# Attention weights times values: one piece of 512 columns in the two steps about each eviction

## What was changed

In the steps with `s % BT` of 0 and 1 (the step in which the eviction comes due, and the one after it), `weigh` is called once, in the second half step, behind that half step's scores, with all 512 columns. All other steps keep a piece of 256 columns in each half step. The last step of the last group keeps its two pieces.

```diff
             def weigh(G, par, s, part):
 
                 half, st = s // BT, s % BT
-                if part == 0:
+                if part != 1:
                     if s == 0:
                         pe.wait_ge(vg_ready, G + 1)
                     if st == 0:
                         wait(pe, o_evac, G * 2 + half)
                     pe.wait_ge(probs_ready, G * ENTRIES + (entry(s, HG - 1) + 1))
-                cols = slice(part * 256, (part + 1) * 256)
+
+                cols = slice(0, 512) if part is None else slice(part * 256, (part + 1) * 256)
                 for k in range(HG):
                     m = nc.tensor.matmul(obank[32 * k:32 * k + 32, cols], v_g[:, par, st, k, :],
-                                         probs[:, slot(G, s), k, cols], start=(st == 0 and part == 0),
+                                         probs[:, slot(G, s), k, cols], start=(st == 0 and part != 1),
                                          stop=(st == BT - 1), skip_group_check=True)
-                if part == 1:
+                if part != 0:
                     m.then_inc(pv_done, 1)
...
-                        if s % BT == 1:
-
-                            for piece in range(2 * part):
-                                weigh(G, par, s - 1, piece)
-                        elif s > 0:
-                            weigh(G, par, s - 1, part)
-                        elif not first:
-                            weigh(G - 1, 1 - par, STEPS - 1, part)
+                        if s % BT < 2:
+
+                            if part == 1 and s > 0:
+                                weigh(G, par, s - 1, None)
+                            elif part == 1 and not first:
+                                weigh(G - 1, 1 - par, STEPS - 1, None)
+                        else:
+                            weigh(G, par, s - 1, part)
```

## What the kernel has to compute

```python
def _L0_attn_ref(x, W_qkv, b_qkv, W_out, b_out):
    ...
    att = jnp.einsum('bthd,bshd->bhts', q, k) / math.sqrt(hs)
    att_prob = jax.nn.softmax(att, axis=-1)
    att_v = jnp.einsum('bhts,bshd->bthd', att_prob, v)
    att_v = att_v.reshape(B, T, C)
    return att_v @ W_out.T + b_out
...
def _L0_ffn_ref(x, w_gate, w_up, w_down):
    ...
    gate = fp4_linear(x, w_gate)
    y = fp4_linear(x, w_up)
    h = jax.nn.silu(gate) * y
    return fp4_linear(h, w_down)
x = L0_attn_x
xn = _layernorm(x, axis=-1)
x = x + _L0_attn_ref(xn, ...) + _L0_ffn_ref(xn, ...)
```

## The kernel as it stood

| what | value |
|---|---|
| median of three runs | 856.79 us |
| the profiled execution's own time | 850.0 us |
| its span in the trace | 848.2 us |
| mean granted TensorE clock | 0.942 of full speed |
| PE busy | 762.2 us (90%) |
| DVE busy | 748.1 us (88%) |
| ACT busy | 641.5 us (76%) |
| values on PE (L1044), 4,096 records of 256 columns | 325.8 us |
| maxima on DVE (L692), 512 reductions | 593.0 us |
| exponentials on ACT (L867), 1,024 | 545.6 us |

### One profiled run, no edit

The page is one execution under the profiler, slowest core; times in us unless marked ns, Lnnn a source line. Parts: engine busy times, 40 slices in busy tenths (PEclk is TensorE's granted clock), DMA queues, the critical chain, the costliest instruction groups (busy, mean ns, idle before and its releaser), DMA issues.

```text
span 848.2 us, 19756 instructions
## 1 busy us (share of the span) xinstructions
PE 762.2 (90%) x6813; PEld 262.5 (31%) x6813; DVE 748.1 (88%) x893; ACT 641.5 (76%) x1246; POOL 170.3 (20%) x226
## 2 busy tenths in 40 slices
PE   2688877999999999989998999899979998999996
PEld 1344530223332233223322333233323332333343
DVE  7889889999999799979997999799979998999552
ACT  2556530699988798879887988698968887999862
POOL 4100014021412141214121412141214121410100
PEclk9699985799999899999998999899989999999998
DMA  5154440202021102020202020202020202020461
GB/s 146 53 137 169 132 142 2 40 15 54 17 54 27 45 18 54 19 53 17 54 20 52 17 54 18 54 18 54 16 55 17 54 16 55 17 54 16 98 157 48
DMA packets 53076, 45.37 MB, mean 53 GB/s; under 512 B 19920, under 2 KB 41824, under 8 KB 52960
## 3 DMA queue, kind: packets, MB, share of 16 engines
q1 hardware_dynamic: 52960, 43.84, 20.3%
HBM read 20.20 MB, written 23.58 MB: 52 GB/s over the span
## 4 chain that ended last, share of the span: by engine, by line
DVE 55%; PE 36%; issue 3%; DMA 3%; ACT 1%; SPq 1%; POOL 0%; DVEq 0%; ACTq 0%; POOLq 0%
DVE mx L692 44%; PE obank L1044 13%; PE mxbank L982 13%; PE bank L1011 3%; PE bank L1029 2%; PE mxbank L957 2%; PE mxbank L959 2%; DVE amax_h L616 1%; DVE late L578 1%; DMA rden_dram<-rden 1%; DMA x_all<-in_x 1%; PE bank L1026 1%; DVE v_all L596 1%; PE bank L949 1%; DMA out_y<-h_all 1%
## 5 line engine op out<-in xcount | busy, mean ns | idle before, releaser
L692 DVE TENSOR_REDUCE mx<-mxbank 128x1 f32<-128x1024 f32 x512 | 593.0, 1214 | 46.4 <-PE mxbank L982 45.8
L867 ACT ACTIVATE probs<-bank 128x512 f32<-128x512 f32 x1024 | 545.6, 598 | 105.0 <-PE bank L1011 90.0
L982 PE MATMUL mxbank<-kst,qst 48*128 48x512 bf16 x1024 | 325.9, 401 | 38.5 <-issue 20.8
L1044 PE MATMUL obank<-probs,v_g 128*32 128x256 f32 x4096 | 325.8, 396 | 0.0
L1011 PE MATMUL bank<-qst,kst 51*128 51x512 bf16 x1024 | 323.3, 392 | 0.9 <-ACT probs L867 0.7
L1044 PEld LDWEIGHTS obank<-probs,v_g 128*32 128x32 f32 x4096 | 84.7, 109 | 189.9 <-issue 118.0
L982 PEld LDWEIGHTS mxbank<-kst,qst 48*128 48x128 bf16 x1024 | 64.2, 95 | 255.2 <-DVE mx L692 174.4
L1011 PEld LDWEIGHTS bank<-qst,kst 51*128 51x128 bf16 x1024 | 69.5, 94 | 27.6 <-ACT probs L867 23.2
L448 POOL TENSOR_TENSOR mrow<-mxT,zero 128x32 bf16<-128x32 f32 x32 | 8.0, 251 | 246.4 <-DVE mxT L700 246.4
L219 POOL TENSOR_TENSOR late<-h_all,amax_h 128x1408 f32<-128x1408 f32 x8 | 20.7, 2589 | 152.1 <-DVE amax_h L630 152.1
L414 POOL TENSOR_TENSOR late<-late 128x1408 f32<-128x1408 f32 x8 | 25.3, 3166 | 60.6 <-DVE late L226 60.6
(11 more groups left out here) (102 smaller groups left out, 444.2 us busy)
## 6 DMA issues: line engine op xcount, KB each, us to landing
stacks_dram<-qk_p SPq DMA_DIRECT2D x96, 128.0 KB
o_dram<-o_e SPq DMA_DIRECT2D x30, 256.0 KB, 2.1
qst<-stacks_dram SPq DMA_DIRECT2D x32, 192.0 KB, 3.7
kst<-stacks_dram SPq DMA_DIRECT2D x32, 192.0 KB, 4.5
x_all<-in_x SPq DMA_DIRECT2D x4, 512.0 KB, 5.9
out_y<-h_all SPq DMA_DIRECT2D x8, 256.0 KB, 2.4
rowmax_dram<-mrow SPq DMA_DIRECT2D x96, 8.0 KB
late<-o_dram SPq DMA_DIRECT2D x3, 512.0 KB, 5.3
```

Source lines behind the costliest of these rows:

```text
L692: nc.vector.tensor_reduce(mx[:, half, col:col + 1], mxbank[n % 2][:, :], AX_X, ALU.max).then_inc(max_read, 1)
L867: nc.scalar.activation(probs[:, slot(G, s), ORDER[j], :], bank[e % 3][:, :], ACT.Exp, scale=SCALE).then_inc(probs_ready, 1)
L982: m = nc.tensor.matmul(mxbank[n % 2][:, s * 512:(s + 1) * 512], qst[64 * p:64 * p + KROWS, par, half, i, t * P:(t + 1) * P], kst[64 * p:64 ...
L1044: m = nc.tensor.matmul(obank[32 * k:32 * k + 32, cols], v_g[:, par, st, k, :], probs[:, slot(G, s), k, cols], start=(st == 0 and part == 0 ...
```

## A guess before measuring

Three engines were taken as nearly level, with a chain of waits through VectorE and TensorE. Full-clock savings mostly vanish in waits; about 1.0 us saved after the jumps takes 856.79 us to 855.7 us, range 852.5 to 858.8 us.

## Measured

Change in run time: +1.6%.

The changed kernel takes 870.25 us (median), the kernel before 856.18 us beside it: the ratio is 1.0161, with an interval from 1.0126 to 1.0196, so it is slower by 1.6%. The profiled execution has a span of 866.6 us, 18.4 us more than the 848.2 us of before. The three engines do the same work: PE is busy for 763.6 us (762.2 before), DVE for 750.1 us (748.1), ACT for 642.5 us (641.5).

The account below looks back on a forecast made before the run.

Parts of the forecast that it names:

- the gap at the loop's jump: At the loop's jump back: TensorE stands 3.5 us, six times; length left unchanged, a quarter microsecond either way each, 1.5 us.
- Sizes inside the loop: Merged value pieces: one of 512 columns takes 1.00 us at full clock, 1.87 instead of 2.02 us at half clock.
- The forecast that gathering the values costs nothing: Step ahead of eviction: 0.14 us saved 32 times, at most 4.5 us, mostly becomes longer TensorE wait for VectorE (slack 0.25 us).
- The prediction's way to slower: Values gathered at step's end push next maxima 0.18 us beyond slack, 31 times, 5.6 us: 862.4 us; slower by over 0.2%: 0.19.

## Looking back

### Why the prediction was wrong

The prediction was 855.7 us in a range from 852.5 to 858.8 us, no change to speak of; the kernel came to 870.25 us, 14.1 us more than the 856.18 us of the kernel before beside it.

**The step that failed: the gap at the loop's jump was left as it was.** The prediction saw six gaps of TensorE of 3.5 us at the jump back, left their length unchanged but for a quarter of a microsecond each, 1.5 us in all, and did not ask what they are. The change adds a second gap of 3.0 to 3.8 us to each of the six jumps: TensorE's waits for nothing that the profile shows go from 20.8 to 37.1 us, 16.3 us more, against 14.1 us more in the median. (The second gaps come to 19.6 us; the first ones are 3.3 us shorter in sum.) TensorE also runs longer at the half granted clock, 47.8 us between the first and the last jump instead of 34.1 us. The second gap is the main cause, and it has nothing to do with what the values do inside the loop. The gaps are fetches of instructions, with a 16 KB instruction transfer in each. The change also takes 48 instructions out of group 0, ahead of the loop; that brings the loop's first instruction to within 11 instructions of the end of the piece in which it is fetched, so that after the jump TensorE runs four matmuls and waits for the next piece. With group 0 alone changed, and the loop untouched, the kernel took 871.71 us against 853.78 us, with the same two gaps at each jump. With the whole change and 12 idle instructions put ahead of the loop it took 844.26 us against 853.78 us, without any such gap.

**The shorter loop was worth more than the prediction gave to the whole change.** The change makes the loop 128 instructions shorter. The prediction doesn't speak of it, and so put it at nothing. With its first instruction (its head) well placed the shorter loop isn't fetched again at all: with group 0 left as before, the loop changed and its head therefore where it was, no gap was left, the 16 KB instruction transfers fell from 70 to 16, and the kernel took 843.77 us against 853.78 us. With the order of before kept, and only the two pieces that already stood together made one, the loop is 64 instructions shorter and it took 837.25 us against 855.93 us: 18.7 us less with no work moved.

**Sizes inside the loop were right.** One piece of 512 columns was put at 1.00 us at the full clock and took 0.99 us; at half the clock it was put at 1.87 us and took 1.86 us.

**The forecast that gathering the values costs nothing fails where there are no gaps.** In the step ahead of the eviction one piece of 512 columns was to save 0.14 us against two of 256, and these were to lengthen TensorE's wait for VectorE in the next step. That wait shrank instead, from 31 times and 7.8 us to 17 times and 4.2 us, and 15 waits for ScalarE to free a score bank (3.2 us) came in its place, where there had been one (0.7 us). In two kernels without gaps, on the same chip, the gathered order took 845.13 us and the old one 837.25 us. The prediction's way to slower, that these values fill the time in which TensorE waits for ScalarE, was priced at 5.6 us: near that size, though no run shows that it works by that wait. With two gaps at each jump no such price is seen: with group 0 alone changed, and so the old order in the loop, the kernel is as slow (871.71 us) as the changed kernel (870.25 us), though its loop is also the longer one, with 40.7 us of gaps instead of 37.1 us. So the order is not the cause of the measured outcome.

What stays open: what the 7.9 us between the two orders are made of. It is not TensorE's waits for ScalarE and VectorE, which between 250 and 870 us come to 18.4 us with the gathered order and to 18.9 us with the old one. Nor is it the mean granted clock alone: at 0.942 one run of the old order took 840.93 us, and one of the gathered order (without gaps, group 0 left as before, on another chip) 846.50 us; at 0.950 and 0.951 the times were 842.61 us gathered (12 idle instructions ahead of the loop, on that other chip) and 836.51 us in the old order. In the profiled executions TensorE ran at the half granted clock between the first and the last jump for 34.1 us with the gathered order and for 17.1 us with the old one, but for 13.7 us in the gathered order with 12 idle instructions ahead of the loop. And no run had the gathered order with one gap at every jump, the case that the prediction was about: with 157 idle instructions at the start the gap came at three of six jumps (851.5 us against 855.63 us).

### What to carry to other kernels

When TensorE stands still at a hardware loop's jump for no reason that the profile shows, look for instruction transfers in that stretch, and count the instructions of the loop and of what lies ahead of it: an edit ahead of the loop can move the time by 2%, and one inside it can be judged only with the loop's first instruction (its head) at an equally good place. A loop short enough to stay with the engine came with 18.7 us less of 856 us here, more than the 7.9 us that lay between the two orders of its values. Before an edit is thrown away or kept, run it once more with a few idle instructions ahead of the loop; here 12 of them were the difference between 870 and 844 us.

### What the hardware showed that was not expected

- From a jump to the next instruction of TensorE 3.4 to 3.9 us pass in the changed kernel, in three parts: the 16 KB transfer of instructions starts 0.9 to 1.1 us after the jump and takes 0.9 to 1.5 us, and TensorE goes on 1.4 to 1.5 us after it has landed. Where the loop stays with the engine, 0.3 us pass. The transfer of the next piece of instructions begins only once TensorE runs again: it began 1.2 to 1.6 us after TensorE had resumed, and the first instruction of that piece ran 4.1 to 4.6 us after TensorE had resumed. About that much work would have to stand between the loop's head and the end of its piece to hide this (an estimate from these jumps); the 11 instructions of the changed kernel lasted 0.6 to 0.8 us.
- A loop of 1,693 or 1,757 instructions stayed with TensorE over all six jumps in four kernels, with no 16 KB transfer in it. One of 1,821 never did, nor did the 1,693 of the changed kernel with the head 11 instructions ahead of its piece's end; with the head some 110 ahead (an estimate) a loop of 1,693 did at three jumps of six. The Trainium skill, page "Runtime: NRT & Kernel Launch", section "Instruction fetch mechanics", gives TensorE room for 2,048 instructions, in pieces of 256. By that figure a loop that touches seven pieces always stayed, and one that touches eight did not always: an estimate, as if one of the eight is given up for the piece behind the loop's end. The same section of the Trainium skill says that a jump outside a window of two pieces forces a fetch and that crossing a piece's border is mostly hidden. The gaps at the jumps agree with the first, but the runs without gaps, of some seven pieces, show that the window is wider on TensorE; and behind a jump the border cost 3.0 to 3.8 us.
- Where TensorE's gap went, ScalarE's own jump became the next to be seen. Timeline of the changed kernel with 117 idle waits at its start, which moved the loop's head by 59 instructions (no gap, 845.13 us), about a jump. L1013 is the line of the scores, L1011 in the changed kernel:

```profile
448.27 2.06 ACT L867 ACTIVATE probs<-bank 128x512 f32<-128x512 f32 x4 [2.16 <-PE bank L1013]
448.92 0.60 PE L1013 MATMUL bank<-qst,kst 51*128 51x512 bf16 x1 [1.51 <-ACT probs L867]
```

TensorE stands for 1.51 us until ScalarE has freed a score bank, and comes back at the half granted clock (0.60 us for a matmul of scores instead of 0.38 us). By the records ScalarE jumps at 445.34 us, an 8 KB transfer of instructions runs from 446.24 to 447.04 us, and ScalarE goes on at 448.08 us. The profile puts ScalarE's idle time down to a matmul that had started at 446.17 us and was long done; at three other jumps of this execution it calls the same time "issue", 7.2 us in all. At the six jumps of this execution TensorE's waits of this kind are 2.00, 1.70, 1.51, 1.62, 1.31 and 1.51 us, 9.7 us in all: so about half of the 20.8 us of gaps of the kernel before comes back as another wait.
